# A recommender's interaction network and top MLP on one core: the dense inputs' part of h1 made during the weight loads

### What is the reference?

```python
for W, b in params:                                    # three layers of 128 maps
    z = relu(einsum('bhd,bkd,hks->bsd', x0, xk, W) + b[None, :, None])
    # layers 0 and 1: half of the maps feed the next layer (xk), half go to direct
logit = sum(concat(direct, axis=1), axis=-1)           # 512 x 256
h = concat([logit, dense_ctx], axis=1)                 # 512 x 272
h = maximum(h @ W_top1 + b_top1, 0)                    # h1: 512 x 512
h = maximum(h @ W_top2 + b_top2, 0)                    # h2: 512 x 256
y = h @ W_top3                                         # 512 x 1
```

### What was edited?

The dense inputs, their weights and h1's bias are loaded behind the other weights at the start, into a part of `x0_pairs` that is free until tile 1 is loaded. PE multiplies them into four PSUM buffers, and ACT keeps the sum with the bias in SBUF (`dense_h1`). In the last tile PE only multiplies logits; the third block's first 480 rows come right after the last contraction. DVE adds `dense_h1` to each block, writing h1, and ACT applies relu in place.

```diff
+        dense_h1 = sb("dense_h1", [P, H1 // P, BATCH])
+        dense_sb, wt1d_sb = x0_pairs[0:DIM, 1, 14, :], x0_pairs[0:DIM, 1, 15, :]
+        acc_dense = [xk_ps[0][:, :], acc[0][:, :], acc[1][:, :], xk_ps[1][:, :]]
 ...
 # SP, ahead of the loads of tile 1
             sp.wait_ge(w_split, 3)
+            sp.wait_ge(dense_ready, H1 // P)
 ...
 # ACT, start
             load(w_sb[2], w2.rearrange("(c p) s -> p c s", p=P), w2_loaded)
+            for out, source in ((dense_sb, dense), (wt1d_sb, wt1[2 * P:, :]), (bt1_sb[:, :], bt1)):
+                load(out, source, dense_loaded)
 ...
             act.wait_ge(bias_loaded, 16)
+            for m in range(H1 // P):
+                act.wait_ge(dense_ready, m + 1)
+                nc.scalar.activation(dense_h1[:, m, :], acc_dense[m], ACT.Identity,
+                                     bias=bt1_sb[:, m:m + 1]).then_inc(dense_kept, 1)
+            act.wait_ge(dense_kept, H1 // P)
 ...
 # ACT, last tile: the loads of dense_sb, wt1d_sb and bt1_sb are gone (7 loads become 4)
 ...
 # ACT, end
             for m in range(H1 // P):
-                act.wait_ge(h1_ready, m + 1)
-                nc.scalar.activation(h1[:, m, :], acc_h1[m], ACT.Relu, bias=bt1_sb[:, m:m + 1]).then_inc(h1_relu, 1)
+                act.wait_ge(h1_added, m + 1)
+                nc.scalar.activation(h1[:, m, :], h1[:, m, :], ACT.Relu).then_inc(h1_relu, 1)
 ...
 # DVE, end
             sum_over_d(1, direct2, last, acc_read[2], TILES, direct2_free)
+            for m in range(H1 // P):
+                dve.wait_ge(h1_ready, m + 1)
+                nc.vector.tensor_tensor(h1[:, m, :], acc_h1[m], dense_h1[:, m, :], ALU.add).then_inc(h1_added, 1)
 ...
 # PE, start
+            pe.wait_ge(dense_loaded, 16 * 3)
+            for m in range(H1 // P):
+                nc.tensor.matmul(acc_dense[m], wt1d_sb[:, m * P:(m + 1) * P], dense_sb,
+                                 start=True, stop=True).then_inc(dense_ready, 1)
             pe.wait_ge(w_split, 3)
+            pe.wait_ge(dense_kept, H1 // P)
             contract(0, 0, S[0], -S[0], PL[0], -PL[0], 0)
 ...
 # PE, last tile, ahead of contract(2, ...)
-                    for m in range(EARLY):
-                        add_dense(m)
                     pe.wait_ge(direct01_free, t + 1)
                     pe.wait_ge(direct2_free, t + 1)
                     for m in range(EARLY):
-                        add_logits(m, slice(0, t * TB), False)
+                        top1(m, early_rows)
 ...
 # PE, end
-            for m in range(EARLY, H1 // P):
-                add_dense(m)
+            top1(EARLY, early_rows)
             pe.wait_ge(direct01_free, TILES + 1)
             pe.wait_ge(direct2_free, TILES + 1)
             for m in range(H1 // P):
-                add_logits(m, slice(BATCH - TB if m < EARLY else 0, BATCH), True).then_inc(h1_ready, 1)
+                top1(m, late_rows if m <= EARLY else slice(0, BATCH)).then_inc(h1_ready, 1)
```

More of the change, by code:

```diff
@@ L139, in build @@
         wt2_sb = sb("wt2_sb", [P, H1 // P, H2])[:, :, :]
-        wt1d_sb = sb("wt1d_sb", [DIM, H1])[:, :]
-        dense_sb = sb("dense_sb", [DIM, BATCH])[:, :]
+        dense_h1 = sb("dense_h1", [P, H1 // P, BATCH])
+        assert 2 * (CHUNKS0 + CHUNKS) * LAYER <= 14 * N
+        dense_sb, wt1d_sb = x0_pairs[0:DIM, 1, 14, :], x0_pairs[0:DIM, 1, 15, :]
         wt3_sb = sb("wt3_sb", [P, H2 // P])
@@ L163, in build @@
         bias_loaded, mlp_loaded = sem("bias_loaded"), sem("mlp_loaded")
+        dense_loaded, dense_ready, dense_kept = sem("dense_loaded"), sem("dense_ready"), sem("dense_kept")
         row_numbers = sem("row_numbers")
@@ L183, in build @@
         direct01_free, direct2_free = sem("direct01_free"), sem("direct2_free")
-        h1_ready, h1_relu, h2_ready, h2_relu = sem("h1_ready"), sem("h1_relu"), sem("h2_ready"), sem("h2_relu")
+        h1_ready, h1_added, h1_relu, h2_ready, h2_relu = sem("h1_ready"), sem("h1_added"), sem("h1_relu"), sem("h2_ready"), sem("h2_relu")
         y_ready, y_copied, y_stored = sem("y_ready"), sem("y_copied"), sem("y_stored")
@@ L467, in tile @@
                 if is_last(t):
-                    for out, source in ((dense_sb, dense), (wt1d_sb, wt1[2 * P:, :]),
-                                        (wt1_sb, wt1[0:2 * P, :].rearrange("(c p) n -> p c n", p=P)),
+                    for out, source in ((wt1_sb, wt1[0:2 * P, :].rearrange("(c p) n -> p c n", p=P)),
                                         (wt2_sb, wt2.rearrange("(c p) n -> p c n", p=P)),
-                                        (wt3_sb[:, :], wt3), (bt1_sb[:, :], bt1), (bt2_sb[:, :], bt2)):
+                                        (wt3_sb[:, :], wt3), (bt2_sb[:, :], bt2)):
                         load(out, source, mlp_loaded)
@@ L494, in _ @@
             evacuate2(TILES - 1, (TILES - 1) % 2, S_TILE * TILES)
-            act.wait_ge(mlp_loaded, 16 * 7)
+            act.wait_ge(mlp_loaded, 16 * 4)
             for m in range(H1 // P):
-                act.wait_ge(h1_ready, m + 1)
-                nc.scalar.activation(h1[:, m, :], acc_h1[m], ACT.Relu, bias=bt1_sb[:, m:m + 1]).then_inc(h1_relu, 1)
+                act.wait_ge(h1_added, m + 1)
+                nc.scalar.activation(h1[:, m, :], h1[:, m, :], ACT.Relu).then_inc(h1_relu, 1)
             for m in range(H2 // P):
@@ L607, in _ @@
             sum_over_d(1, direct2, last, acc_read[2], TILES, direct2_free)
+            for m in range(H1 // P):
+                dve.wait_ge(h1_ready, m + 1)
+                nc.vector.tensor_tensor(h1[:, m, :], acc_h1[m], dense_h1[:, m, :], ALU.add).then_inc(h1_added, 1)
         @block.tensor
         def _(pe):
+            early_rows, late_rows = slice(0, BATCH - TB), slice(BATCH - TB, BATCH)
             def contract(layer, parity, s, s_before, p, p_before, z_parity):
@@ L639, in contract, with top1 @@
                         last.then_inc(split_used, 1)
-            def add_dense(m):
-                nc.tensor.matmul(acc_h1[m], wt1d_sb[:, m * P:(m + 1) * P], dense_sb, start=True, stop=False)
-            def add_logits(m, rows, stop):
+            def top1(m, rows):
                 for c in range(2):
                     last = nc.tensor.matmul(acc_h1[m][:, rows], wt1_sb[:, c, m * P:(m + 1) * P], logits[:, c, rows],
-                                            start=False, stop=stop and c == 1)
+                                            start=(c == 0), stop=(c == 1))
                 return last
+            pe.wait_ge(dense_loaded, 16 * 3)
+            for m in range(H1 // P):
+                nc.tensor.matmul(acc_dense[m], wt1d_sb[:, m * P:(m + 1) * P], dense_sb,
+                                 start=True, stop=True).then_inc(dense_ready, 1)
             pe.wait_ge(w_split, 3)
+            pe.wait_ge(dense_kept, H1 // P)
             contract(0, 0, S[0], -S[0], PL[0], -PL[0], 0)
@@ L666, in tile @@
                 else:
-                    pe.wait_ge(mlp_loaded, 16 * 7)
+                    pe.wait_ge(mlp_loaded, 16 * 4)
                     pe.wait_ge(acc_read[2], t)
-                    for m in range(EARLY):
-                        add_dense(m)
                     pe.wait_ge(direct01_free, t + 1)
```

### What did one profiled run look like?

One profiled execution on the slowest core, in us unless ns is written; L12 is line 12 of the kernel. 1 busy time (PEld: TensorE's weight loads), 2 busy tenths in 40 slices (PEclk: granted clock), 3 DMA queues, 4 the chain that ended last, 5 costly groups with the idle time before them and its releaser, 6 DMA issues.

```text
span 640.4 us, 7593 instructions
## 1 busy us (share of the span) xinstructions
PE 597.6 (93%) x2004; PEld 377.0 (59%) x2004; DVE 552.5 (86%) x498; ACT 348.0 (54%) x433; POOL 518.6 (81%) x340
## 2 busy tenths in 40 slices
PE   0069899999999999999999999999999999999998
PEld 0046566666656666666666666666666666666553
DVE  1379979999999999999999999999999999999550
ACT  3254636565564747466555747465655647465322
POOL 5678999989898998989899998989898956748250
PEclk9989999999999999999999999999999999999999
DMA  9678181644628091735637190825537180902000
GB/s 224 183 265 320 23 316 48 244 131 153 219 72 299 16 337 21 271 101 176 197 108 263 35 337 3 298 74 203 170 141 230 62 307 0 327 17 71 1 0 0
DMA packets 74957, 100.25 MB, mean 157 GB/s; under 512 B 16033, under 2 KB 30369, under 8 KB 74946
## 3 DMA queue, kind: packets, MB, share of 16 engines
q1 hardware_dynamic: 65248, 94.18, 42.8%
q10 hardware_dynamic: 4578, 4.66, 2.7%
q0 software_dynamic: 5120, 1.29, 1.7%
HBM read 94.10 MB, written 6.00 MB: 156 GB/s over the span
## 4 chain that ended last, share of the span: by engine, by line
PE 87%; POOL 8%; issue 2%; DMA 2%; SPq 1%; ACT 0%; POOLq 0%
PE acc L623 38%; PE acc L632 30%; PE acc L637 15%; POOL gathered L313 5%; POOL plain L322 3%; PE split L692 1%; DMA gathered<-tables,rows_now 1%; DMA x_scratch<-gathered 1%; PE split L647 1%; DMA ids_sb<-ids 0%; PE acc L647 0%; SPq L249 0%; PE xk_ps L647 0%; PE split L643 0%; PE xk_ps L697 0%
## 5 line engine op out<-in xcount | busy, mean ns | idle before, releaser
L322 POOL TENSOR_TENSOR plain<-x_pairs,xk_sb 128x1024 f32<-128x1024 f32 x144 | 341.0, 2393 | 44.2 <-ACT xk_sb L428 43.2
L423 ACT CAST prod_hi<-split 128x1024 fp32r<-128x1024 f32 x224 | 223.7, 1014 | 200.8 <-DVE split L536 197.6
L536 DVE TENSOR_TENSOR split<-x_pairs,xk_ps 128x1024 f32<-128x1024 f32 x224 | 273.3, 1227 | 34.6 <-DMA x_pairs<-x_scratch 8.0
L623 PE MATMUL acc<-plain,w_plain 128*128 128x512 f32 x608 | 286.3, 595 | 3.0 <-POOL plain L322 3.0
L545 DVE TENSOR_TENSOR prod_lo<-split,prod_hi 128x1024 fp32r<-128x1024 f32 x224 | 272.3, 1219 | 14.0 <-ACT prod_hi L423 14.0
L632 PE MATMUL acc<-prod_hi,w_lo 128*128 128x512 f32 x448 | 236.4, 528 | 37.6 <-ACT prod_hi L423 37.6
L313 POOL DMA_INDIRECT gathered<-tables,rows_now x160 | 154.0, 962 | 47.1 <-issue 32.7
L632 PE MATMUL acc<-prod_hi,w_hi 128*128 128x512 f32 x448 | 177.1, 395 | 0.0
L623 PEld LDWEIGHTS acc<-plain,w_plain 128*128 128x128 f32 x608 | 115.1, 190 | 93.0 <-issue 76.2
L637 PE MATMUL acc<-prod_lo,w_hi 128*128 128x512 f32 x448 | 140.5, 395 | 0.0
L632 PEld LDWEIGHTS acc<-prod_hi,w_lo 128*128 128x128 f32 x448 | 85.3, 190 | 85.8 <-issue 72.0
(11 more groups left out here) (31 smaller groups left out, 49.0 us busy)
## 6 DMA issues: line engine op xcount, KB each, us to landing
x_pairs<-x_scratch SPq DMA_DIRECT2D x80, 1024.0 KB, 7.2
x_scratch<-gathered SPq DMA_DIRECT2D x64, 72.0 KB
gathered<-tables,rows_now POOLq DMA_INDIRECT x160
x_other<-x_scratch SPq DMA_DIRECT2D x32, 80.0 KB
x_other<-x_scratch SPq DMA_DIRECT2D x16, 96.0 KB
x_scratch<-gathered SPq DMA_DIRECT2D x64, 6.0 KB
wt_sb<-wt ACTq DMA_DIRECT2D x2, 512.0 KB, 4.5
x_scratch<-gathered SPq DMA_DIRECT2D x16, 54.0 KB
```

The source lines that it names most:

```text
L322: nc.gpsimd.tensor_tensor(plain[:, plain_buffer(g), 0:k, :], x0_pairs[:, parity, c:c + k, :], over_chunks(xk[:, parity, :], k), ALU.mult). ...
L423: nc.scalar.copy(prod_hi[:, buf, 0:k, :], split[:, psum_buffer(g), 0:k, :]).then_inc(hi_ready, 1)
L536: nc.vector.tensor_tensor(split[:, psum_buffer(g), 0:k, :], x0_pairs[:, parity, c:c + k, :], over_chunks(xk_ps[parity][:, :], k), ALU.mult ...
L623: last = nc.tensor.matmul(out, w_plain[layer][:, g, j, :], plain[:, slot, j, :], start=start, stop=False)
```

### How long did it take before?

| what | us |
|---|---|
| median of 3 runs | 643.3 (643.11 to 643.7) |
| the profiled execution | 642.25, span 640.4 |
| PE busy | 597.6 (93%) |
| DVE busy | 552.5 (86%) |
| POOL busy | 518.6 (81%) |
| ACT busy | 348.0 (54%) |
| share of the chain that ended last: PE, POOL, issue, DMA | 87%, 8%, 2%, 2% |
| one DVE multiply of 128x1024 out of PSUM (L536) | 1.227 |

### Did it help?

Run time stayed within half a per cent, down by 0.33%.

The changed kernel takes 641.95 us (median of 8 runs, 640.77 to 643.27), the kernel before 644.25 us in the runs beside it (643.11 to 645.02). The ratio is 0.9967, with a 95% interval of 0.9954 to 0.9979: 1.4 to 3.0 us faster. The profiled execution took 641.05 us, with a span of 639.2 us, 1.2 us less than that of before.

What follows compares the result with a forecast made beforehand. PE's work behind the last tile's contractions was taken as the bound. From 643.3 us, 0.2 us ahead of the last contraction and 1.3 us behind it came off, giving 641.8 us, with 640.9 to 643.2 in 8 of 10 cases.

Steps and rivals of the forecast that it cites:

- Ahead of the last contraction four dense matmuls go: Last tile, before the last contraction: about 2 us of PE work leaves, PE waits for the first low part, gain about 0.2 us.
- the early rows of the third block take the place of the dense matmuls: Behind the last contraction, while ACT and DVE make logits: four 480-column matmuls replace four dense ones, about same length, no gain.
- A full block becomes a narrow one: After the last logits: one full block less and one 32-column part more on PE, a gain of about 1.3 us.
- The added DVE pass: Last tile's h1 blocks: about 0.6 us more DVE work, hidden because PE needs each block later than it is finished.
- The start costs nothing: Kernel start: three loads, four matmuls and four activations added, no cost expected as ACT idles 5.71 us before the first copy.
- The way to slower that was named: Kernel start: three loads each hold ACT 4.66 us, about 4.5 us reaches the first products, time 646 us; slower had chance 0.10.

### Why was the prediction right, and where it was off?

The forecast was 641.8 us, 0.2% or more faster the likeliest; measured were 641.95 us and a ratio of 0.9967. That the two times lie within 0.2 us is in part luck: the forecast took 1.5 us off 643.3 us, but in the runs beside the changed kernel the kernel before took 644.25 us, so the measured gain was 2.3 us. The main cause of the gain is as forecast: PE's work behind the last contraction got shorter, because the third block of h1 is begun while ACT and DVE make the last logits, in the time that the dense matmuls had filled. With both parts of the change that work, from the first late logits matmul to h2, takes 3.14 us, before 4.43 us. Each part alone does less: with the dense part moved but the third block made whole at the end, PE stood idle 1.59 us for the logits and the kernel was 0.1 to 1.5 us faster than before (0.56 us in its trace); with the third block begun early but the dense matmuls left at the end, the kernel was between 0.6 us faster and 0.9 us slower.

Point by point:

- *Ahead of the last contraction four dense matmuls go, about 2 us, and only 0.2 us comes back, as PE then waits for the first low part.* Right in size: that stretch lost 0.26 us. But only the low part was named as what PE waits for; the longer wait, 1.32 us, stands ahead of it at ACT's first high part. The price of a unit of work on the busiest engine was that of the next wait, not its duration.
- *Behind the contraction the early rows of the third block take the place of the dense matmuls at about the same length: no gain there.* This step was off: 0.25 us was gained, because the two are not of the same length. From the last low part to the first late logits matmul PE's own work took 2.46 us with the dense matmuls. With the early rows it would have taken about 2.07 us (an estimate: the last of them starts at 624.49 us, and they follow each other by 0.40 us), and 0.14 us of the 0.39 us saved went into a new wait for the logits: before, the logits were ready at 624.55 us and PE's weight load for them began only at 624.94 us; after, it begins 0.11 us behind the logits. With nothing at all in the dense matmuls' place the stretch took 2.21 us, just as with the early rows there, so it is the logits that set it now. What was left out is that the dense matmuls have 16 rows of weights: the weight load for the logits came after 0.76 us idle, and that is PE's own time in going from 16-row weights to 128-row weights, not a wait for data. The same 0.76 us stands ahead of the same step at 604.10 us, where the data had been ready for long; DVE, which makes the logits, had done nothing in the 6.88 us before 603.65 us.

```profile
603.16 0.18 PEld L643 LDWEIGHTS xk_ps<-dense_sb,wt1d_sb 16*128 16x128 f32 x1 [0.24 <-issue]
...
603.65 2.36 DVE L536 TENSOR_TENSOR split<-x_pairs,xk_ps 128x1024 f32<-128x1024 f32 x2 [6.88 <-ACT xk_ps L428]
604.10 0.30 PEld L647 LDWEIGHTS acc<-logits,wt_sb 128*128 128x128 f32 x2 [0.76 <-issue]
```

- *A full block becomes a narrow one: about 1.3 us.* Right: 4.43 - 3.14 = 1.29 us, and 4.40 - 3.14 = 1.26 us between the changed kernel with the third block made whole at the end and the changed kernel itself, which differ in just that.
- *The added DVE pass of about 0.6 us per block is hidden.* Right: it takes 0.69 us, and relu of the fourth block ends at 629.72 us, while PE began the 16 matmuls of h2 at 628.17 us, comes to the fourth block with the seventh of them (at about 630.7 us, as they are 0.43 us apart), and took the same 11.03 us from the first of them to the end as before.
- *The start costs nothing, as ACT is idle 5.71 us before the first copy.* Right within what the runs can tell, and nearer to the edge than was thought. The way to slower that was named, each of the three loads holding ACT for 4.66 us, did begin: the first held it for 4.74 us, the other two for 0.44 and 0.45 us, and ACT reached its table load at 14.46 us, 5.6 us later than before. But before, ACT had waited 1.69 us for each of two later weight loads, so the delay shrank, and 1.69 us of idle time was still left ahead of the first copy. The start's work alone, added to the kernel before, gave a ratio of 1.0003 (0.9992 to 1.0013). The changed kernel without the start's work was 1.8 to 3.5 us faster than before, so a price of a few tenths stays open.

In sum 0.26 + 0.25 + 1.29 = 1.80 us, against 1.5 forecast, and 1.4 to 3.0 us measured. Whether the 2.3 us between the medians (2.1 us by the ratio) hold a few tenths beyond the 1.80 that the traces show was not settled: single runs of one kernel differ by up to 3 us.

The Trainium skill's page "TensorE: Matmul & The Clock Gate", section "LDWEIGHTS (loading the stationary operand)", says that a weight load's time goes by its columns, not by its rows. The trace agrees: 0.18 us for a load of 16 rows, 0.19 us for one of 128, both of 128 columns. The matmuls differ little too: 0.43 us from one dense matmul of 16 rows and 512 columns to the next, 0.40 us between logits matmuls of 128 rows and 480 columns. Beyond that, the exchange of the two was to PE's gain by the changes between 16 and 128 rows that are no longer there.

The page "DMA: Bandwidth & Descriptors" of the Trainium skill, section "Issuing engines are not separate DMA queues", calls the sequencer's time to initiate a DMA usually small relative to the DMA. The trace agrees for the last two loads of the start, 0.44 and 0.45 us, but not for the first: the issue of a 32 KB load behind the weights took 4.74 us, about half of the 9.92 us from its start to the end of PE's wait for all three loads at 18.67 us.

### What carries over to other kernels?

Ask of each freed stretch of the bottleneck engine which wait comes next there: 2.0 us taken out ahead of a contraction gave 0.26 us, and the same work taken out where the engine had other work to put in its place gave the rest. Look for work that depends on nothing late, move it to where the engine is idle for other reasons, and fill the hole with part of what has to stand behind the wait; most of the gain came only with both together. And check whether the engine or its data is the late one at a wait, by the end of the producer, not by the idle time that a row shows.

### What did the runs show of the hardware?

- A change in the number of rows of PE's weights had a price in these traces: from 16 rows to 128 the weight load came after 0.76 us idle in place of 0.24; from 128 to 16 it came after 0.36 us behind float32r matmuls, and after 0.70 us behind float32 ones. Between the matmuls themselves it was less: from the last dense one (624.42 us) to the first late logits one (624.94 us) 0.52 us, in place of 0.43, as the weight load then began together with its matmul and not one matmul ahead. Beginning the third block early between two dense blocks has that change twice more, and cost 0.74 us by the trace where 0.4 to 0.5 was expected (0.3 us by the medians).
- PE's clock fell once in the tail, in one of the six traces. In the trace of the kernel with the start's work alone, the granted clock was 1.00 up to about 625.8 us, 0.68 on average from there to 631.1 us, and 1.00 again (a mean between the 2.4 and 1.2 GHz levels). The columns are the window, its length, the busy time of PE, PE's weight loads, DVE, ACT and POOL, then PE's clock, the DMA share and GB/s:

```profile
622.40:625.80 3.40, 3.40 (x15) 1.74 (x14) 0.69 (x1) 0.83 (x2) 0.00 (x0) 1.00 0.00 0
625.80:631.10 5.30, 5.30 (x11) 2.28 (x11) 0.00 (x0) 1.81 (x3) 0.00 (x0) 0.68 0.00 0
631.10:640.00 8.90, 8.80 (x21) 2.99 (x19) 0.00 (x0) 2.13 (x4) 0.00 (x0) 1.00 0.00 0
```

  Just before, PE had done the 16-row and the 32-column matmuls. The eight matmuls of the last two blocks took 5.38 us in place of 3.68, and the execution lost 1.7 us. The trace of the kernel before, with the same last tile, has no such fall. In the execution with the fall the mean granted clock was 0.992, in the other five traces 0.995. Of the timed runs, the mean was 0.992 in 6 of 29 of the kernel before, 2 of 12 of that kernel with the start's work alone, 1 of 8 of the changed kernel and none of the 30 of the three other kernels tried; where the clock fell in those without a trace, and why, is not shown.
